# Five moves of instructions in a two-layer vision tower with routed experts

**Trace summary.** One profiled execution on the slowest core, in us unless ns is written; L12 is line 12 of the kernel. 1 busy time (PEld: TensorE's weight loads), 2 busy tenths in 40 slices (PEclk: granted clock), 3 DMA queues, 4 the chain that ended last, 5 costly groups with the idle time before them and its releaser, 6 DMA issues.

```text
span 260.4 us, 5810 instructions
## 1 busy us (share of the span) xinstructions
PE 243.2 (93%) x2348; PEld 173.4 (67%) x2348; DVE 156.4 (60%) x347; ACT 94.2 (36%) x208; POOL 62.7 (24%) x91
## 2 busy tenths in 40 slices
PE   8999999999999999999998999998799899999980
PEld 4776877788777869986657887887576244444440
DVE  0157879946785477687789765877623235444451
ACT  1152675534101869802758343105100122222230
POOL 8100000020001047631000001294620472222224
PEclk9999999999999999999999999999999999999998
DMA  6960000049800510029700001996244331000000
GB/s 228 370 273 0 3 5 3 3 164 430 376 2 0 196 48 0 3 56 395 306 3 3 6 3 26 383 350 132 56 122 123 85 99 35 15 14 11 15 17 12
DMA packets 10345, 28.45 MB, mean 109 GB/s; under 512 B 2300, under 2 KB 7552, under 8 KB 8656
## 3 DMA queue, kind: packets, MB, share of 16 engines
q1 hardware_dynamic: 8256, 24.48, 26.0%
q0 software_dynamic: 1056, 2.23, 3.1%
q10 hardware_dynamic: 1008, 1.38, 1.5%
HBM read 25.26 MB, written 3.28 MB: 110 GB/s over the span
## 4 chain that ended last, share of the span: by engine, by line
PE 70%; DVE 16%; ACT 5%; issue 4%; POOL 3%; POOLq 1%; DVEq 0%
PE ps L1654 11%; PE ps L1381 7%; PE ps L1580 5%; PE ps L1408 5%; PE ps L1681 4%; PE ps L1587 4%; PE ps L1233 4%; PE ps L1199 4%; PE ps L1311 3%; PE ps L1292 3%; DVE small L846 3%; DVE soft L854 2%; PE ps L1261 2%; PE ps L1280 2%; PE ps L1670 2%
## 5 line engine op out<-in xcount | busy, mean ns | idle before, releaser
L1654 PE MATMUL ps<-ex,soft 128*64 x64 | 30.4, 599 | 1.1 <-ACT soft L732 1.1
L1656 PE MATMUL ps<-ex,soft 128*64 128x512 f32 x64 | 30.4, 599 | 0.0
L1580 PE MATMUL ps<-hT,sh 128*128 128x288 f32 x64 | 16.7, 412 | 2.6 <-DVE big L1063 2.6
L1292 PE MATMUL ps<-cst,soft 128*128 128x128 f32 x128 | 17.6, 279 | 1.5 <-ACT ex L567 0.5
L1182 DVE SCALAR_TENSOR_TENSOR big<-big,ps 128x512 f32<-128x512 f32 (+1 forms) x9 | 5.6, 627 | 20.9 <-ACT big L739 20.9
L1654 PEld LDWEIGHTS ps<-ex,soft 128*64 128x64 f32 x64 | 8.0, 136 | 13.8 <-issue 13.0
L750 ACT ACTIVATE oT<-ps 128x512 f32<-128x512 f32 (+1 forms) x9 | 4.9, 550 | 32.9 <-PE ps L1670 32.7
L1292 PEld LDWEIGHTS ps<-cst,soft 128*128 128x128 f32 x128 | 13.7, 140 | 4.6 <-ACT late L582 2.6
L1311 PEld LDWEIGHTS ps<-ex,late 128*64 128x64 f32 x512 | 15.6, 138 | 1.4 <-issue 1.4
L1311 PE MATMUL ps<-ex,late 128*64 128x34 f32 x512 | 16.5, 225 | 0.0
L582 ACT ACTIVATE late<-ps 128x288 f32<-128x288 f32 x32 | 13.0, 410 | 9.2 <-PE ps L1292 8.7
(11 more groups left out here) (210 smaller groups left out, 542.7 us busy)
## 6 DMA issues: line engine op xcount, KB each, us to landing
ex<-in_experts SPq DMA_DIRECT2D x8, 1536.0 KB, 10.7
w_sb<-in_w SPq DMA_DIRECT2D x2, 1024.0 KB, 7.0
ex<-in_patches SPq DMA_DIRECT2D x6, 288.0 KB, 6.0
sh<-in_shared SPq DMA_DIRECT2D x1, 1536.0 KB, 6.9
slot_in<-late SPq DMA_DIRECT2D x8, 128.5 KB, 13.9
soft<-slot_in SPq DMA_DIRECT2D x8, 128.5 KB, 2.3
sh<-in_w_fc SPq DMA_DIRECT2D x1, 1024.0 KB, 7.4
ex<-in_w_proj SPq DMA_DIRECT2D x1, 1024.0 KB, 6.9
```

The source lines that it names most:

```text
L1292: last = tr(into[:, j * P:(j + 1) * P], soft[:, n % 2, 2 * t:2 * t + 2, :].rearrange("p a b -> p (a b)"), ident)
L1580: last = mm(ps[:, up_bank(i, g), 0:HALF], sh[:, at + k * INNER + m * P:at + k * INNER + (m + 1) * P], hT[:, k, cols(H)], start=(k == 0), s ...
L1654: mm(into[0:PART, :], xsT[:, s % 2, k, 0:PART], ex[:, bass.ds(expert[s] * EW + begin, INNER)], start=(k == 0), stop=(k == DC - 1))
L1656: last = mm(into[PART:SLOT, :], xsT[:, s % 2, k, PART:SLOT], ex[:, s * EW + begin:s * EW + begin + INNER], start=(k == 0), stop=(k == DC - 1))
```

**Starting point.**

| what | value |
|---|---|
| median of 3 runs | 262.17 us (261.6 to 264.08) |
| profiled execution, its own time | 262.14 us |
| span of its trace | 260.4 us |
| PE (TensorE matmuls) busy | 243.2 us, 93% |
| DVE (VectorE) busy | 156.4 us, 60% |
| ACT (ScalarE) busy | 94.2 us, 36% |
| POOL (GpSimd) busy | 62.7 us, 24% |
| mean granted TensorE clock | 0.996 |
| chain that ended last | PE 70%, DVE 16%, ACT 5%, issue 4%, POOL 3% |

**Task.**

```python
h = _L0_tok_ref(x, L0_tok_W_proj, L0_tok_b_proj, L0_tok_pos_emb)
h = _layernorm(h + _L0_attn_ref(h, L0_attn_Wq, L0_attn_Wk, L0_attn_Wv, L0_attn_W1, L0_attn_W2), axis=-1)
h = _layernorm(h + _L0_ffn_ref(h, L0_ffn_fast_b, L0_ffn_w_fc, L0_ffn_w_proj, L0_ffn_u, L0_ffn_v, L0_ffn_gate), axis=-1)
h = _layernorm(h + _L1_attn_ref(h, L1_attn_Wqkv, L1_attn_Wout), axis=-1)
h = _layernorm(h + _L1_ffn_ref(...), axis=-1)
# _bitlinear in _L0_ffn_ref: scale = mean(|w|) of each row, w rounded to -1, 0, 1
# _L1_ffn_ref:
top_idx = jnp.argmax(logits, axis=-1)
top_score = jax.nn.sigmoid(jnp.max(logits, axis=-1))
# each token goes through the one expert top_idx, scaled by top_score, and all through
shared = jax.nn.silu(xf @ sh_gate) * (xf @ sh_up) @ sh_down
return hidden_states + routed + shared
```

**Modification.** Five moves, with no arithmetic changed. In the list of ScalarE, the copy of the second slot's transposed rows goes ahead of the first slot's tanh. In the list of VectorE, the row maxima of the fourth set of layer 0 and the third set's division go ahead of the scale of the ternary weights; shared gate 3 goes ahead of the positions, and gate 4 between the positions and the choice of the slots' experts. In the list of TensorE, in both layers, `heads` of the third set goes ahead of the products with the values of the fourth, in layer 1 also ahead of a token-major transpose (`in_last`).

```diff
--- before.py
+++ after.py
@@ -739,8 +739,8 @@
                 nc.scalar.activation(mids[:, s % 2, :], bank(1 + 2 * (s % 2)), ACT.Tanh, scale=0.5).then_inc(th_done, 1)
 
             tokens_out(0)
+            tokens_out(1)
             gate_tanh(0)
-            tokens_out(1)
             for s in range(SLOTS):
                 if s >= 2:
                     act.wait_ge(y_done, s - 1)
@@ -894,11 +894,10 @@
                 scores_norm(n0)
                 scores_max(n0 + 2)
                 scores_norm(n0 + 1)
-                if layer == 0:
-                    ternary_scale(fc_nat, fc_half, fc_nhalf, fc_scale, "fc")
                 scores_max(n0 + 3)
                 scores_norm(n0 + 2)
                 if layer == 0:
+                    ternary_scale(fc_nat, fc_half, fc_nhalf, fc_scale, "fc")
                     for b in range(3):
                         fc_block(b)
                     first_gate(0)
@@ -1100,6 +1099,7 @@
             dve.wait_ge(score_t, 1)
             V.tensor_scalar(score[0:TILE, :], score[0:TILE, :], 1.0, 0.5, ALU.add, ALU.mult).then_inc(score_ready, 1)
             shared_gate(2)
+            shared_gate(3)
 
             dve.wait_ge(route_done, 3)
             dve.wait_ge(ohot_ready, 1)
@@ -1128,6 +1128,7 @@
                                         ALU.add))
             link(V.scalar_tensor_tensor(first[0:TILE, :], npart[0:TILE, :], 1.0, first[0:TILE, :], ALU.min, ALU.mult))
             V.tensor_tensor(posi[0:TILE, :], posf[0:TILE, :], first[0:TILE, :], ALU.add).then_inc(pos_ready, 1)
+            shared_gate(4)
 
             link(V.tensor_tensor(send, sstart, nslot, ALU.add))
             ws = wk[:, :].rearrange("p (s e) -> p s e", e=EXPERTS)
@@ -1135,7 +1136,7 @@
                                  send.unsqueeze(1).to_broadcast([P, SLOTS, EXPERTS]), ALU.is_ge))
             link(V.tensor_reduce(eslot, ws, AX.X, ALU.add))
             V.tensor_scalar(eint[:, :], eslot, float(EXPERTS - 1), None, ALU.min).then_inc(pos_ready, 1)
-            for i in range(3, 2 * IC):
+            for i in range(5, 2 * IC):
                 shared_gate(i)
 
             def base(t):
@@ -1367,10 +1368,10 @@
                 values(n0 + 2)
                 before_last()
                 weights(n0 + 3)
+                heads(n0 + 2)
                 if in_last:
                     in_last()
                 values(n0 + 3)
-                heads(n0 + 2)
 
             def down(n, H, w, src, depth, wait, chunks=(0, 1)):
```

**Effect.** The edit saved 1.3% of the run time.

| | before | after |
|---|---|---|
| median | 262.24 us (261.6 to 264.08, 4 runs) | 259.21 us (259.01 to 260.06, 4 runs) |
| ratio | | 0.9873, 95% interval 0.9834 to 0.9912 |
| profiled execution, its own time / span | 262.14 / 260.4 us | 259.35 / 257.5 us |

A forecast was written before the change was run, and what follows sets the result against it. The prediction took TensorE, busy 93% of the span, as the limit, with only its few idle stretches to win. 2.35 + 1.05 + 0.4 - 0.7 = 3.1 us took 262.17 to about 259.1 us, range 257.9 to 260.7.

The forecast's parts named there:

- The gates: Shared expert: with gate 3 earlier, TensorE's 2.55 us wait ahead of block 5 shrinks to 0.2 us; gain 2.35 us.
- The scatter: Ahead of the first slot: later positions delay it, TensorE waits for rows, 2.35 us gain becomes about 1 us loss; 263 us.
- The second slot's copy: Slots: the copy runs under the first slot's products, so TensorE's 1.06 us wait for the second slot's rows goes; gain 1.05 us.
- The heads of layer 1: Layer 1, third set: moving 0.66 us of heads ahead bares the wait for the last division; loss 0.7 us.
- Layer 0: The 0.48 us wait for the fourth set's subtraction goes, less about 0.1 us for heads awaiting a copy; gain 0.4 us.
- the four places: TensorE idle stretches the change touches: shared expert 2.35, slots 1.05, layer 0 0.4 us gained; layer 1 0.7 us lost.

**Why the prediction was right.**

The main cause of the 3.0 us gain is the order of the shared expert's gates on VectorE. With gates 3 and 4 alone moved to their new places, the stretch from the last heads to the first slot's transposes fell from 36.17 to 33.72 us, and the whole change has 33.73 there: 2.4 of the 3.1 us that the traces show. Point by point:

- **The gates, forecast 2.35 us, measured 2.44.** The reasoning was that TensorE's 2.55 us wait ahead of block 5 ends with gate 3, that gate 3's tanh had been ready more than 4 us earlier, and that gate 3 fits mostly into idle time of VectorE. This mechanism held: the long wait is gone. Two sizes in it were off and cancelled, so that the closeness of the sum is partly luck. From start to start of the matmuls the wait had cost 2.80 us, not the 2.55 that the profile names; and 0.36 us were left ahead of block 6, not the 0.2 that the prediction allowed, because gate 4 ended at 184.15, when block 5's last matmul had already started (183.78). Both gates were needed. With gate 3 alone moved, the wait came back at block 6 with 0.90 us, and the stretch took 34.52 us.
- **The scatter, feared as the way to a slower kernel.** The fear was that the later positions hold up the scatter of the tokens, so that TensorE waits for the first slot's rows. The scatter began 1.09 us later, at 184.31 us in place of 183.22, of which 0.80 us is the shift of the whole stage by what lies ahead of it, layer 1's loss above all. The first slot's load was issued at 193.11, and TensorE took up the slot at 196.89 without a wait. Only 0.1 us was lost a little later, between the second slot's transposes and the first product (0.42 us in place of 0.31); the rows do not show what it waited for. The time from the first slot's middle transposes on was 48.25 to 48.27 us in every variant, so nothing came back behind them.
- **The second slot's copy, forecast 1.05 us, measured 1.18 in the whole change and 1.27 alone.** The prediction was that TensorE's wait for the second slot's rows goes when their copy no longer stands behind the first slot's tanh, and this mechanism was right. The size was read from the wait of 1.06 us that the profile names, and the gap is a little longer: in the kernel before, the last product of the first slot started at 203.84 and the next at 205.50, 1.66 us apart where the usual step is 0.43, so 1.23 us were to be won, and 0.04 at the product behind it. The whole change shows 0.1 us less than the copy alone because of the 0.1 us named above, which lies in the same stretch.
- **The heads of layer 1, forecast as a loss of 0.7 us, measured 0.72.** The prediction took the transposes of the third set's heads for the work that TensorE did while VectorE divided the last set, and so it was. From the start of the last values to the last heads it took 3.21 us before (159.15 to 162.36) and 3.21 after (159.95 to 163.16), with the heads' work in between before and none after: the wait grew from 0.57 to 1.15 us. What the heads cost ahead of the values, 0.49 us of their own and 0.23 of waiting for ScalarE's copy before them, is the loss. The prediction had instead taken their 0.66 us of busy time and no such wait, so that its size was met partly by luck. With the heads put back in both layers, the stretch took 10.61 us, as before the change.
- **Layer 0, forecast 0.4 us, measured 0.20.** This is the term that was mis-sized by the largest share. The forecast was that the 0.48 us wait for the fourth set's subtraction goes when its maxima come earlier, less 0.1 us for heads that wait for a copy. With the heads put back the earlier maxima won 0.52 us (18.71 to 18.19), about the 0.48 us of the wait. But the early heads cost 0.32 us there, not the 0.1 that was allowed: 0.24 ahead of the products that follow the last values (4.84 us in place of 4.60 from the last transposes of the weights) and 0.09 within them. The row of the early heads' weight load names a wait of 0.30 us for ScalarE's copy; what made up the rest was not tried.

The 0.2 us missed in layer 0 and the 0.1 us won beyond the forecast at each of the gates and the copy cancelled in the sum: 3.1 us forecast, 3.11 in the traces. Right were the four places, the direction of each and the mechanism; that the sum agrees to a hundredth is luck. The changed kernel would be faster without one of its parts: with the heads back behind the values it took 258.04 us, where the changed kernel took 259.21 and, in a second set of runs, 259.42.

What the prediction did not see is a second cost of the same 2.55 us wait. In 22 of 38 later executions the kernel before took 263.58 us or more, the others 261.72 to 262.88; the mean granted clock of TensorE was 0.984 to 0.990 in the first and 0.994 to 0.996 in the others. With ten idle matmuls put into the wait, all 12 executions took 261.76 to 262.80 us. No trace of an execution of the upper group was kept. But with the second slot's copy alone moved, which leaves the wait as it was, a trace caught the granted clock at 0.50 right behind it, and the three blocks there took 7.72 us in place of 6.06. So the wait had two prices: the 2.4 us that the change always won back, and in about half of the executions a further 1.7 to 1.9 us (7.72 less 6.06, and the medians of the two groups, 262.05 and 263.93). Nine of the ten executions of the changed kernel show nothing of the second; the tenth took 261.05 us at a mean clock of 0.986, which stays unexplained. In the four runs of the result three executions of the kernel before were in the lower group, so its median did not hold this second part.

**What to carry to other kernels.**

Where a strict list on one engine holds short items that release another engine, put each as soon as its input is ready and before it is needed, and follow the wait to the next item: moving one gate won 1.65 us and sent 0.90 us on to the next block. Before moving work ahead of a product, ask what it was covering: 0.66 us of transposes were done while a division ran, and moving them up cost 0.72 us. Size a gain by the starts of the matmuls on either side of a wait: here the waits that the profile names were 0.2 us short of what was won. The Trainium skill ("Trainium Architecture — The Big Picture", section "Inside one NeuronCore") says that each engine has its own instruction stream and that they synchronize only through semaphores; the traces agree, since the gains and losses of the moves came from places in a list, at equal work (5810 instructions before and after).

**What the runs showed of the hardware.**

TensorE's clock can fall behind a wait of 2.55 us. In the run with the copy alone moved, the granted clock was about 1.00 up to the end of that wait and 0.50 (1.2 of 2.4 GHz) for about 3 us behind it, and 24 matmuls took 7.72 us; behind the same wait in the kernel before's profiled execution it stayed at 1.00 and they took 6.06. It did not happen each time: the upper group, which it would explain, held 22 of 38 executions. None of the 8 executions with 0.90 us of waiting left (gate 3 alone moved) and none of the 12 with the wait filled, all but 0.40 us, showed such a group; but one of the ten executions of the changed kernel took 261.05 us at a mean clock of 0.986, and no trace of it was kept. The mean clock alone proves no fall: with the heads put back the profiled execution has 0.990, and its clock was at 0.50 only behind TensorE's last work (from 251 us on). The Trainium skill ("TensorE: Matmul & The Clock Gate", section "Part 1: The HAM clock gate") says that TensorE falls to half its clock when it has been idle and returns with activity; the granted clock of this run agrees, 0.50 and then 1.00 again.

The releaser that a row names can be one of two that end together. Before, the last heads of layer 1 were put down to ScalarE's copy, which ended at 162.24; VectorE's division had ended at 162.21. After, that copy ended 3.35 us ahead of the heads (159.81 against 163.16), and they still came 0.57 us behind the division's start (162.59), as before (161.79 to 162.36). So the division was enough to set that time, and taking the copy away would not have won it.

A stop of TensorE cost more than the idle time that the profile shows ahead of the matmul. From start to start, less the usual step, it cost 2.80 us ahead of block 5 where 2.55 stood, 1.15 ahead of block 6 with gate 3 alone moved where 0.90 stood (182.55 to 183.86, and 0.08 behind), and 1.27 in the slots where 1.06 stood, which is what the copy alone won when it removed that stop.
